# Two heads stacked in one 128-row state, updated and read in four 64x64 tiles, with the bias row kept apart

### What is the reference?

```python
def step(carry, inp):
    W, bb = carry                      # W: 64x64 per head, bb: 1x64 per head
    xq_c, xk_c, xv_c = inp             # 64 tokens x 64 features per head
    lr = jax.nn.sigmoid(jnp.einsum('bhkc,hcd->bhkd', xk_c, theta) + tb)
    eta = token_eta * (BASE_LR * lr / HD)
    Z1 = xk_c @ W + bb
    mu = Z1.mean(-1, keepdims=True)
    std = jnp.sqrt(Z1.var(-1, keepdims=True) + EPS)
    x_hat = (Z1 - mu) / std
    y = g * x_hat + be
    grad_output = y - (xv_c - xk_c)
    gxh = grad_output * g
    grad_x = (HD * gxh - gxh.sum(-1, keepdims=True) - x_hat * (gxh * x_hat).sum(-1, keepdims=True)) / (HD * std)
    dW = jnp.einsum('bhkc,bhkd->bhcd', eta * xk_c, grad_x)
    db = (eta * grad_x).sum(-2, keepdims=True)
    Wn, bn = (W - dW, bb - db)
    Zq = xq_c @ Wn + bn
    ...
```

### What was edited?

- The state holds two heads above each other in 128 rows, in two banks (one for each sequence), with both halves of the heads in each bank. Keys and queries are copied out of PSUM as they lie, 128 rows at once.
- `predict` reads the state in 64x64 tiles: row half r (which head of a twin) and column half c (which sequence). The two row halves write to different banks, so a result takes two banks, half filled. `BANKS` may name two that aren't neighbours; every read of such a result is then split in two.
- The bias is a state of its own in bank 2. Its update takes 8 more matmuls, with weights of 128 rows and 32 columns; ScalarE copies it out twice and GpSimd splits it into three bf16 parts in three operations (step `x`). `predict` adds it by 8 more bf16 matmuls of 128 columns with a 0/1 matrix as weights.
- The state takes three banks and five are left for the rest.
- For the first chunk of a pair the state is read from the SBUF copy of the initial values.
- `ORDERS` and `BANKS` are new.

```diff
-        kT1_t = sb("keys1", [128, H, 2 * K])
-        kT1 = kT1_t[0:C]
-        qT1_t = sb("queries1", [128, H, 2 * K])
-        qT1 = qT1_t[0:C]
+        w_sb_t = sb("w_sb", [128, 2 * HW])
+        w_sb = w_sb_t[:, 0:HW].rearrange("p (f c n) -> p f c n", f=2, c=2)
+        kT1_t = sb("keys1", [128, 2 * HW])
+        kT1 = kT1_t[:, 0:HW].rearrange("p (f n) -> p f n", f=2)
+        qT1_t = sb("queries1", [128, 2 * HW])
+        qT1 = qT1_t[:, 0:HW].rearrange("p (f n) -> p f n", f=2)
         k_tok = sb("k_tok", [128, HW])
-        k_sc = sb("k_sc", [128, H, C])
+        k_sc = sb("k_sc", [128, HW])
+        scales = sb("scales", [128, H, 32])
+        bias32, residue = sb("bias32", [128, 2, PB // 2]), sb("residue", [128, 2, PB // 2])
+        lead, second = sb("lead", [128, 2, PB // 2], BF16), sb("second", [128, 2, PB // 2], BF16)
+        parts = sb("parts", [128, 2, PB // 2], BF16)
...
+        def both(name):
+
+            low, high = two_banks[name]
+            spans = [(low, 0, 2)] if high == low + 1 else [(low, 0, 1), (high, 1, 2)]
+            return [(ps[:, b:b + end - r, 0:PB].rearrange("p r (g d) -> p r g d", d=HD), slice(r, end)) for b, r, end in spans]
+
+        def by_parity(ap):
+
+            return ap.rearrange("p (g r d) -> p r g d", g=4, r=2)
...
+            def begin_two(name):
+
+                low, high = (int(BANKS[ring[0] + n]) for n in range(2))
+                ring[0] += 2
+                assert low < high
+                emptied(low)
+                emptied(high)
+                count[high] += 1
+                last_use[low] = last_use[high] = (high, count[high])
+                fills[name] = (high, count[high])
+                two_banks[name] = (low, high)
+                return low, high
...
-            def predict(b, src, f):
-
-                for h in range(HH * f, HH * (f + 1)):
-                    for c in range(2):
-                        last = mm(bank[b][64 * c:64 * c + 64, (h % HH) * HD:(h % HH + 1) * HD],
-                                  src[:, h, 64 * c:64 * c + 64], w_sb[:, f, c, h % HH, :], start=True, stop=True)
-                end(last, b)
+            def predict(into, src, f, state, bias, wait_bias):
+
+                for g in range(4):
+                    n = slice(g * HD, (g + 1) * HD)
+                    for r in range(2):
+                        rows_r = slice(64 * r, 64 * r + 64)
+                        for c in range(2):
+                            mm(bank[into[r]][64 * c:64 * c + 64, n], src[rows_r, f, g * 128 + 64 * c:g * 128 + 64 * c + 64], state(rows_r, c)[:, n],
+                               start=(g == 0), stop=False, skip_group_check=True)
+                wait_bias()
+                for s in range(2):
+                    for r in range(2):
+                        rows_r = slice(64 * r, 64 * r + 64)
+                        for c in range(2):
+                            last = mm(bank[into[r]][64 * c:64 * c + 64, 0:PB].rearrange("p (k s d) -> p k s d", k=2, s=2)[:, :, s, :],
+                                      pick_bf[rows_r, 2 * c + s:2 * c + s + 1].broadcast_to([64, 64]),
+                                      bias[rows_r, f, :].rearrange("p (k d) -> p k d", k=2), start=False, stop=(s == 1), skip_group_check=True)
+                end(last, into[1])
...
-                    b = begin(f"z_{g}")
-                    pe.wait_ge(S["w_ready"], (SLOTS + 2) * p + s + 1)
+                    into = begin_two(f"z_{g}")
                     ready(f"kT_{g}")
-                    predict(b, kT1, f)
+                    if j == 0:
+                        predict(into, kT1, f, lambda rows_r, c: w_first[rows_r, f, :], parts_first, lambda: None)
...
+                    pe.wait_ge(S["w_ready"], (SLOTS + 2) * p + s + 2)
+                    if s:
+                        pe.wait_ge(S["bias_copied"], g)
                     pe.wait_ge(S["k_scaled"], g + 1)
                     pe.wait_ge(S["grad_ready"], g + 1)
-                    for h in range(HH):
-                        for c in range(2):
-                            last = mm(bank[2 * f + c][0:C, h * HD:(h + 1) * HD], k_sc[64 * c:64 * c + 64, HH * f + h, :],
-                                      grad[64 * c:64 * c + 64, h, :], start=False, stop=(h == HH - 1), skip_group_check=True)
+                    for n in range(4):
+                        for r in range(2):
+                            for c in range(2):
+                                h, rows_c = 2 * n + r, slice(64 * c, 64 * c + 64)
+                                last = mm(bank[c][64 * r:64 * r + 64, PB * f + n * HD:PB * f + (n + 1) * HD],
+                                          k_sc[rows_c, HALF * f + h * HD:HALF * f + (h + 1) * HD],
+                                          grad[rows_c, h, :], start=False, stop=(n == 3), skip_group_check=True)
+                    for k in range(2):
+                        for i in range(4):
+                            h, at = 2 * (2 * k + i % 2) + i // 2, PB // 2 * f + k * HD
+                            last = mm(bank[2][32 * i:32 * i + 32, at:at + HD], scales[:, HH * f + h, :], grad[:, h, :],
+                                      start=False, stop=(k == 1), skip_group_check=True)
                     last.then_inc(S["dw_done"], 1)
...
             def state0(f):
-                first = w_first[:, f, :, :].rearrange("p h d -> p (h d)").unsqueeze(1).broadcast_to([C, 2, HALF])
-                nc.scalar.copy(ps[0:C, 2 * f:2 * f + 2, :], first)
-                nc.scalar.copy(w_sb[:, f, :, :, :].rearrange("p b h d -> p b (h d)"), first).then_inc(S["w_ready"], 1)
+                nc.scalar.copy(ps[:, 0:2, PB * f:PB * (f + 1)], w_first[:, f, :].unsqueeze(1).broadcast_to([128, 2, PB]))
+                nc.scalar.copy(bias_cols(f), bias_first[:, f, :]).then_inc(S["w_ready"], 1)
 
             def state(f):
-                nc.scalar.copy(w_sb[:, f, :, :, :].rearrange("p b h d -> p (b h d)"),
-                               ps[0:C, 2 * f:2 * f + 2, :].rearrange("p a c -> p (a c)")).then_inc(S["w_ready"], 1)
-
-            def split_heads(key, dst, f):
-
-                src = filled(act, key).rearrange("p (g t) -> p g t", g=4)
-                d = dst[0:HD, HH * f:HH * (f + 1), :].rearrange("p (g e) t -> p g e t", e=2)
-                nc.scalar.copy(d[:, :, 0, :], src[0:HD])
-                nc.scalar.copy(d[:, :, 1, :], src[HD:128]).then_inc(drained(key), 1)
+                nc.scalar.copy(w_sb[:, f, :, :], ps[:, 0:2, PB * f:PB * (f + 1)]).then_inc(S["w_ready"], 1)
+                nc.scalar.copy(bias32[:, f, :], bias_cols(f))
+                nc.scalar.activation(lead[:, f, :], bias_cols(f), ACT.Identity, scale=residue1[:, :]).then_inc(S["bias_copied"], 1)
+
+            def turned(key, dst, f):
+
+                src = filled(act, key)
+                nc.scalar.copy(dst[:, f, :], src).then_inc(drained(key), 1)
...
+                    for src, rs in both(f"z_{g}"):
+                        last = nc.scalar.activation(by_parity(sq[:, :])[:, rs], src, ACT.Square)
+                    last.then_inc(S["z_squared"], 1)
...
-                    P.tensor_tensor(k_sc[:, hs, 0:HD], heads(k_tok[:, cols]), per_head(scl[:, hs]), ALU.mult)
-                    P.tensor_copy(k_sc[:, hs, HD:C], scl[:, hs].unsqueeze(2)).then_inc(S["k_scaled"], 1)
+                    P.tensor_tensor(heads(k_sc[:, cols]), heads(k_tok[:, cols]), per_head(scl[:, hs]), ALU.mult)
+                    P.tensor_tensor(scales[:, hs, 0:REP], scl[:, hs].unsqueeze(2).broadcast_to([128, HH, REP]),
+                                    twin_mask.unsqueeze(1).broadcast_to([128, HH, REP]), ALU.mult).then_inc(S["k_scaled"], 1)
...
+            def split_bias(p, s):
+                p, s, j, f, g, hs, cols = slot_of(p, s)
+                pool.wait_ge(S["bias_copied"], g + 1)
+                P.tensor_tensor(residue[:, f, :], bias32[:, f, :], lead[:, f, :], ALU.subtract).then_inc(S["bias_step"], 1)
+                pool.wait_ge(S["bias_step"], 2 * g + 1)
+                P.tensor_scalar(second[:, f, :], residue[:, f, :], residue2[:, :], None, ALU.mult).then_inc(S["bias_step"], 1)
+                pool.wait_ge(S["bias_step"], 2 * g + 2)
+                P.tensor_tensor(parts[:, f, :], residue[:, f, :], second[:, f, :], ALU.subtract).then_inc(S["bias_ready"], 1)
```

More of the change, by code:

```diff
@@ L29 @@
 HALF = HH * HD
-C = HD + 1
+PB = 4 * HD
+REP = 6
 EPS_K, LN_EPS, TTT_EPS = 1e-4, 1e-5, 1e-6
@@ L64, in shape_constants @@
     head_of_feat = np.arange(FEAT) // M
+    bias_row = np.arange(128) % 32
     same = (head_of_dim[:, None] == head_of_feat[None, :]).astype(np.float32)
@@ L96 @@
[L96 to L109, removed]
@@ new lines @@
+    "ACT": ("001001111001110001110111010100001101011010010010rkkl0la10va00qqv1kpssdekl11ladvavweqkqlwk0d1lffaedvq1eawvw00dq11kkoffl"
+           "leadv11qea11wv0d0kqwolak1vf0f1dl00eewawdvofkkl1qqafvek0wd0l1eawvo0dl0av0kd0flqqmaef1ve0wk0dkqq1lloa0vw01eqmfdwfea0d1wv"
```

(118 more changed lines are left out.)

66 lines of the change are left out of this document (31 added, 35 removed).

### Where does the old version spend its time?

How to read it: one execution, slowest core, us unless ns; L and a number is a source line. 1 busy time by engine, 2 the same in 40 slices (tenths; PEclk the granted TensorE clock), 3 DMA queues, 4 the chain that set the end, 5 groups by cost and what they waited for, 6 DMA issues and landing times.

```text
span 985.0 us, 27065 instructions
## 1 busy us (share of the span) xinstructions
PE 930.1 (94%) x10918; PEld 708.3 (72%) x10918; DVE 783.2 (80%) x1956; ACT 659.2 (67%) x1247; POOL 332.6 (34%) x434
## 2 busy tenths in 40 slices
PE   6689999999999989899999999999999999999997
PEld 5466566686787776677778776687878766777784
DVE  4845449887978778997889869997888966888884
ACT  3463355799666576698766576699765565787764
POOL 1970002133341421224342322233442332446542
PEclk9689979999999999999999999999999997999999
DMA  9000010000000010000000010000000000000000
GB/s 337 11 2 1 1 43 2 2 2 1 3 1 3 12 44 1 2 2 1 3 13 2 12 34 12 1 3 2 3 12 2 5 19 12 2 3 13 2 2 21
DMA packets 15863, 16.03 MB, mean 16 GB/s; under 512 B 2045, under 2 KB 14333, under 8 KB 15357
## 3 DMA queue, kind: packets, MB, share of 16 engines
q1 hardware_dynamic: 15741, 14.31, 4.7%
HBM read 10.12 MB, written 2.10 MB: 12 GB/s over the span
## 4 chain that ended last, share of the span: by engine, by line
PE 78%; DVE 9%; ACT 8%; issue 2%; DMA 1%; POOL 1%; SPq 0%; POOLq 0%; DVEq 0%; ACTq 0%
PE ps L532 12%; PE ps L593 6%; PE ps L599 6%; PE ps L525 5%; PE ps L587 5%; PE ps L576 5%; PE ps L617 5%; PE ps L507 3%; PE ps L514 3%; PE ps L481 3%; PE ps L472 3%; PE ps L504 2%; PE ps L434 2%; PE ps L398 2%; PE ps L586 1%
## 5 line engine op out<-in xcount | busy, mean ns | idle before, releaser
L1358 POOL TENSOR_TENSOR gbase<-zhat,gamma 128x512 f32<-128x512 f32 x64 | 81.6, 1275 | 320.0 <-DVE scl L1125 312.6
L1366 POOL TENSOR_TENSOR zq_sqq<-zq_sqq,qinv 128x512 f32<-128x512 f32 x64 | 67.9, 1062 | 253.8 <-DVE qinv L1149 253.8
L593 PEld LDWEIGHTS ps<-grad,k_sc 64*65 64x65 f32 x2048 | 67.4, 138 | 22.6 <-issue 19.6
L786 ACT COPY w_sb<-ps 65x1024 f32<-65x1024 f32 x66 | 66.5, 1007 | 23.6 <-PE ps L593 20.0
L532 PEld LDWEIGHTS ps<-w_sb,keys 65*64 65x64 f32 x2048 | 66.2, 139 | 21.3 <-issue 13.0
L532 PE MATMUL ps<-w_sb,keys 65*64 65x64 f32 x2048 | 73.7, 225 | 6.0 <-ACT keys L794 4.4
L593 PE MATMUL ps<-grad,k_sc 64*65 64x64 f32 x2048 | 75.6, 224 | 1.4 <-DVE grad L1143 1.4
L532 PEld LDWEIGHTS ps<-w_sb,queries 65*64 65x64 f32 x2048 | 65.1, 138 | 16.0 <-issue 7.7
L532 PE MATMUL ps<-w_sb,queries 65*64 65x64 f32 x2048 | 72.6, 224 | 3.4 <-DVE feats L1015 1.2
L599 PEld LDWEIGHTS ps<-h,pack_ttt 128*128 128x128 f32 x512 | 64.2, 195 | 12.1 <-issue 6.4
L576 PE MATMUL ps<-pack_ttt,h 128*128 128x512 f32 x128 | 71.0, 642 | 1.9 <-DVE feats L1015 1.3
(11 more groups left out here) (252 smaller groups left out, 2339.3 us busy)
## 6 DMA issues: line engine op xcount, KB each, us to landing
x<-in_x SPq DMA_DIRECT2D x8, 256.0 KB, 3.3
xc<-x SPq DMA_DIRECT2D x16, 128.0 KB, 2.4
out_x<-xc SPq DMA_DIRECT2D x14, 128.0 KB, 2.4
pack_ttt<-in_ttt SPq DMA_DIRECT2D x1, 1216.0 KB
keys<-in_gam_bet_rows SPq DMA_DIRECT2D x1, 1024.0 KB
w_sb<-in_compose SPq DMA_DIRECT2D x1, 1024.0 KB, 9.0
zq_sqq<-in_wmod SPq DMA_DIRECT2D x1, 768.0 KB, 4.7
pack_expert<-in_expert SPq DMA_DIRECT2D x1, 680.0 KB, 15.8
```

Source lines behind the costliest of these rows:

```text
L593: last = mm(bank[2 * f + c][0:C, h * HD:(h + 1) * HD], k_sc[64 * c:64 * c + 64, HH * f + h, :], grad[64 * c:64 * c + 64, h, :], start=Fals ...
L786: nc.scalar.copy(w_sb[:, f, :, :, :].rearrange("p b h d -> p (b h d)"), ps[0:C, 2 * f:2 * f + 2, :].rearrange("p a c -> p (a c)")).then_in ...
L1358: P.tensor_tensor(gbase[:, cols], zhat[:, cols], gamma2[:, cols], ALU.mult).then_inc(S["g_hat"], 1)
L1366: P.tensor_tensor(heads(zq_hat[:, cols]), heads(zq_hat[:, cols]), per_head(qinv[:, hs]), ALU.mult).then_inc(S["zq_ready"], 1)
```

### How fast was the old version?

| | before |
|---|---|
| median of 3 runs | 986.19 us |
| span of the profiled execution | 985.0 us |
| TensorE matmul busy | 930.1 us (94%) |
| TensorE weight load busy | 708.3 us (72%) |
| VectorE busy | 783.2 us (80%) |
| ScalarE busy | 659.2 us (67%) |
| GpSimd busy | 332.6 us (34%) |
| granted TensorE clock, 150 to 900 us | 0.98 of full speed |
| DMA | 16.03 MB, mean 16 GB/s |

### Did it help?

The kernel now needs 2.7% less time.

The changed kernel takes 959.43 us (median; 959.05 to 961.13) against 986.97 us: ratio 0.973, 95% interval 0.971 to 0.975. It is faster, as forecast, by 27.5 us where 58 us were forecast. The profiled execution has a span of 957.5 us, 27.5 us under the one before. In two later series the kernel before took 983.96 us and 985.43 us, so the size of the gain is known to 2 or 3 us.

What follows compares the result with a forecast made beforehand. The prediction took TensorE to bound the kernel, busy for 930.1 of 985.0 us. Its terms, 985 - 65 (TensorE) - 10 (ScalarE copies) + 18 (given back), gave 928 us, range 895 to 985 us.

Steps and rivals of the forecast that it cites:

- TensorE bounds the kernel, and four tiles run together: Whole kernel: TensorE busy 930.1 of 985.0 us; with four 64x64 tiles 32 records take 0.50 us, against about 1.01 us.
- The rival, a sequencer that lets a record pass only each 31 to 34 ns: Predicts and updates: added records cost 67 us however many tiles stand ready, time about 1035 us; slower had 0.12.
- TensorE saves 65 us: Predicts and updates: 128 x 0.36 + 64 x 0.29 = 65 us saved, all on the path.
- Lighter ScalarE copies on the chain give 10 us: ScalarE loses 74 us of half-height copies, gains about 50 us; 10 us gained where the chain runs through such copies.
- Longer way of the bias, paired banks and VectorE give back 18 us: Update to next predict: GpSimd's three added operations, two banks per predict and VectorE at about 85% cost some 18 us.

### Why was the prediction right in direction and twice too large?

The main cause of the gain, stated outright: the 64x64 matmuls of the state run in four tiles at once instead of two. With only their loop order changed, so that consecutive matmuls found two tiles and not four, the changed kernel took 1.008 of the time of the kernel before; as it is, it takes 0.973. The four tiles are thus worth 0.035, about 34.5 us, and the rest of the change (the bias kept apart, the new orders and banks, the copies of full height) costs 0.008, 7 to 8 us, together. How that divides between orders, banks and bias wasn't parted; with the whole way of the bias left out the changed kernel took 944.56 us, 14 us less.

By the spans of the profiled executions the forecast was 985 - 65 (TensorE's work) - 10 (ScalarE) + 18 (given back) = 928 us. Measured were 985.0 - 52.3 (TensorE's busy time) + 24.8 (its idle time) = 957.5 us. So 12.7 us were missing in the first term, and 16.8 us in the idle time, for which the forecast had 8 net.

**TensorE bounds the kernel, and four tiles run together.** Right. A block of 32 narrow records went from 1.01 us to 0.62 us in a state read, and from 1.09 us to 0.59 or 0.49 us in an update; from start to start a record went from 30 to 15 ns. The rival, a sequencer that lets a record pass only each 31 to 34 ns, is refuted by this. (Its time was given as 1035 us; its own terms, 985 + 67, make 1052 us.) The eight bias matmuls of a read took 0.11 us, 14 ns each. The Trainium skill says in "TensorEngine Tiling (Array Packing)", under Key Properties, that different tiles can load weights and multiply in parallel; the blocks above agree. It says in "TensorE: Matmul & The Clock Gate", under Back-to-back issue gap, that a single matmul of up to 64 columns has an issue floor of about 25 ns. The fp32 matmuls here, two records each, started every 30 ns and don't go below it; the bf16 matmuls of 128 columns, one record each, took 14 ns each on four tiles, which is below it, and the measurement decides.

**TensorE saves 65 us.** Mis-sized: its busy time fell by 52.3 us, and the blocks account for 45 to 51 us of that (128 x 0.28 us for the reads, 64 times 0.14 to 0.24 us for the updates); a granted clock of 0.978 against 0.968 may have given some of the rest. The step that failed is that a whole block was halved, 1.01 to 0.50 us. Only its stream halved, 30 to 15 ns a record. A block behind matmuls of another shape holds a fixed 0.13 to 0.14 us on top, before and after alike, and so took 0.62 us. A read took 0.73 us with the bias instead of 0.65 us, 128 times, is 10 us. The update with its bias took 0.85 to 0.95 us instead of 0.80 us, 64 times, 3 to 10 us more. The bias matmuls of an update alone take 0.36 us, a price that the old layout, with the bias as row 65 of the same tile, didn't pay at all.

**Lighter ScalarE copies on the chain give 10 us.** Not seen as a gain of its own. ScalarE's busy time fell by 80 us (659.2 to 579.2) and not by the 24 us that were foreseen (74 less, 50 more): the copies of the state, which the forecast left out, took 37.5 us instead of 66.5 us. Yet the kernel with two tiles had all that too (581.6 us) and was slower than before; TensorE's waits on ScalarE added up to 20.2 us before and 21.2 us after.

**Longer way of the bias, paired banks and VectorE give back 18 us.** This is the step that failed most. TensorE's idle time grew by 24.8 us (54.9 to 79.7), while forecast were 18 given back and 10 gained, 8 net. It comes in two parts. With two tiles at a time it stood at 66.5 us: 11.6 us come with the bias, the orders and the banks. With the same orders, banks and way of the bias, the faster blocks alone brought another 13.2 us, and this is what no term of the forecast held: that a part of what TensorE saves turns into waiting. Of what it named, the way of the bias through GpSimd was not the cause: with the three splitting operations gone and the state reads free of that wait, GpSimd was busy for 103.5 us less and the kernel took 961.3 us, no gain. (Its work had grown by 112.2 us, 332.6 to 444.8, and not by 86.) The paired banks were not tested by themselves. TensorE's waits on VectorE grew by 13.2 us (24.0 to 37.2); 6.6 of these are state reads that wait for a PSUM bank which VectorE has still to read out (1.2 to 7.8 us), and 4.7 are updates that wait for their gradient (1.4 to 6.1 us). So the banks may have a share in it, and how large it is stays open.

**Why a part of TensorE's saving was lost.** The account that fits the runs is that VectorE stands right behind TensorE, in an order that is fixed for both. In three kernels VectorE was relieved by taking two of its sums in each slot over half the columns; the prices of that, and the chains, bear on it:

| | TensorE and VectorE in the chain | 26 to 32 us less of VectorE's busy time change the time by |
|---|---|---|
| before | 78% and 9% | 0.000 (0, give or take 4 us) |
| changed, two tiles at a time | 74% and 11% | not measured |
| changed | 58% and 27% | -0.003 (3, give or take 5 us) |
| changed, bias left out (31.1 us less of TensorE's busy time) | 31% and 50% | -0.014 (14, give or take 8 us) |

And a microsecond taken from TensorE seems to buy less the further one goes: from two tiles to four 47.7 us of busy time gave 34.5 us (0.72); leaving the bias out then took 31.1 us more of busy time, with work of ScalarE and GpSimd, and gave 14 us (0.46, with an interval from about 0.25 to 0.7). So VectorE isn't the new bound: relief of it alone gave 3 us where 12 to 30 us had been expected. The two engines pace each other: in some stretches the chain runs through TensorE, in others through VectorE, and from 150 to 900 us they are busy for 94% and 90%. The direction of the three prices is as this account wants it, but their intervals touch, so it is borne out and not proven, and it doesn't part VectorE's speed from the order and the banks that tie the two engines. The forecast weighed VectorE by its share of the span (it foresaw 85%, 83% came) and not by how little room the stretch from 150 to 900 us had left, where it already had 85% before.

### What carries over to other kernels?

A saving on the busiest engine is worth its full size only as long as the next engine has room in the same stretch: look at the busy share of the second engine in the steady stretch, not over the span, and count with less than the full saving (here 0.72 of it, and about half in a second step). Matmuls of 64x64 should be issued so that consecutive ones fall in four different tiles; here the loop order alone was worth 3.5% of the time. Don't halve a short block as a whole: find its rate from start to start and its fixed part, by comparing one block with two in a row, and halve the rate alone. What is split off to make the tiles fit (here a bias row) has its own price in small matmuls, 0.11 and 0.36 us a block, and has to stand in the sum.

### What did the runs show of the hardware?

- Records of 64 fp32 columns started every 30 ns in a read on two tiles of 65x64 and every 15 ns on four of 64x64, a factor of 2. A block of 32 took 1.08 and 0.62 us behind matmuls of another shape, a factor of 1.7, and 0.94 and 0.49 us (31 records) right behind a block like it. What the fixed 0.13 to 0.14 us are spent on was not tested.
- The bf16 records of 128 columns on the same four tiles, right behind the fp32 ones, took 14 ns each (0.11 us for 8).
- Matmuls of 128 rows and 32 columns of weights with 64 moving columns, four column tiles, took 0.36 us for 16 records behind 64x64 tiles.
- VectorE's product of two SBUF tiles of 128x512 (`tmp` from `gbase` and `zhat`) took 748 ns in the mean before and 812 ns after, and 829 ns with the splitting on GpSimd taken away; so that splitting isn't what slows it. The cause stays open.
